# Where ScalarE's two PSUM copies stand in its order: one step earlier, ahead of the exponentials of the step that makes them

## The chip, the cores and the metric

The kernel runs on one core of a Trainium2 chip. The metric is device time in microseconds (us) of that core. "Before" is the median of 3 runs. A profile is one more execution, taken by the hardware profiler; its span runs from the first to the last instruction. Engines: PE (TensorE, with PEld for its weight loads), DVE (VectorE), ACT (ScalarE), POOL (GpSimd), SP (the DMA queue's own engine).

## The reference, cut to what matters

One transformer block over x of shape (4, 512, 128). The attention has 16 heads of 64 columns and 4 "nodes" per token and head. A router picks 2 nodes for each token, each node has its own causal softmax over its members with rotary positions counted inside the node, and the two results are mixed by the router's weights:

```python
logits = (x @ wr).reshape(B, N, H, K_NODES).transpose(0, 2, 1, 3)
tk_vals, tk_idx = jax.lax.top_k(logits, TOP_K)
tk_w = jax.nn.softmax(tk_vals, axis=-1)
for n in range(K_NODES):
    qr = q * c + _rotate_half(q) * s
    kr = k * c + _rotate_half(k) * s
    scores = jnp.einsum('bhid,bhjd->bhij', qr, kr) * SCALE
    scores = jnp.where(causal[None, None] & mk, scores, NEG)
    probs = jax.nn.softmax(scores, axis=-1)
    outs.append(jnp.einsum('bhij,bhjd->bhid', probs, v))
y = (tk_w[..., None] * gathered).sum(axis=3)
```

Behind it come the output projection, a gated residual, and a feed-forward part with one shared and seven routed experts. The change touches the attention alone.

## The kernel before, in words

All engines' programs are written out by hand, with semaphores between them. The attention is a pipeline over 64 heads (4 batches of 16) with four steps each, 256 steps in all. Step k is head n = k // 4 and row block s = k % 4; block s has 128 query rows and (s + 1) x 128 key columns, so the work grows from s = 0 to s = 3. I write (n, s) for a step. Each engine runs its own loop over k, and in it these pieces, in this order:

- PE (lines 1162 to 1187): `scores(k)`, two score tiles (one for each of the two nodes that a token takes part in) into PSUM banks 0 to 3; `flip(k + 2)`, three transposes of the rotated queries and keys into one of banks 4 to 6; `prob_rows(k - 4)`, s + 1 transposes of the mixed probabilities of an older step into the next of banks 4 to 6. At s = 2 of odd heads `values`; at s = 2 of some heads `project_value`, and of heads 10, 18, ... 58 `attention_rows` (32 matmuls). At s = 3 `project(n + 3)`, the next query and key projection.
- DVE (862 to 884): `row_max(k)`, the negated row maximum of the two score tiles; `weigh_b(k - 3)`, the second half of the mix into `acc`; `inverse_sums(k - 1)`, the reciprocal of the exponentials' row sums; at s = 0 and 1 `products` for the rotation of head n + 2; at s = 3 of heads 10, 18, ... 58 `residual`; and one piece of the angle work for a later span of 8 heads, among them `angle_product` (line 758), two long multiplies, at (n, 1) of heads 6, 14, ... 46 and at (n, 2) of heads 8, 16, ... 48 (and of early heads).
- ACT (553 to 570): `keep_qk(k + 1)` copies what `flip(k + 1)` left in PSUM to `QK`, where `scores(k + 1)` reads it; `move_pt(k - 5)` copies what `prob_rows(k - 5)` left in PSUM to `accT` (in `arena`), where `values` reads it; `weigh_a(k - 2)` is the first half of the mix; at s = 2 of heads 5, 10, 18, 26, 34, 42 and 50 `trigonometry` (two sines of 2048 columns between two loads of function tables); `exponentials(k)`, two exponentials with row sums; then at s = 2 `keep_y` or `keep_value`, which copy results of `values` and `project_value`.
- POOL (434 to 442): the rotation of the next heads in four parts, `split` at s = 1 of heads 4 to 51 (it halves weights for the feed-forward part), and `coefficients(k - 1)`, which needs `inverse_sums(k - 1)` and is needed by `weigh_a(k - 1)`. `flip` of a head needs its last rotation part (line 410).

Banks 4 to 6 are handed out by turns in PE's order (lines 233 to 248). A turn waits until the copy of the turn three before it is done:

```python
turns = [("t", 0), ("t", 1)]
for k in range(STEPS + 2 * TB):
    if k + 2 < STEPS:
        turns.append(("t", k + 2))
    if 0 <= k - 4 < STEPS:
        turns.append(("pt", k - 4))
```

So `prob_rows(k - 4)` waits for `keep_qk(k + 1)` (semaphore `t_ev`), beside `weigh_b(k - 4)` (semaphore `acc_done`), and `flip(k + 2)` waits for `move_pt(k - 6)`. `scores(k)` waits for `keep_qk(k)`, and at s = 0 and s = 3 for the exponentials two steps back, at s = 1 and 2 three steps back. `project(n + 3)` at (n, 3) waits for the `residual` of the same step where there is one (`x1_done`) and for the newest `keep_y`, at odd n that of (n, 2) (`y_ev`).

Of the kernel before, what the change touches and what calls it, by code (L numbers as in the profile page):

```python
# [19 lines left out]
STEPS = NH * TB  # L20
# [17 lines left out]
def block_kernel(nc, x, wq, wk, wv, wr, wo, w_router, w_up, w_gate, w_down, ws_up, ws_gate, ws_down,  # L38
                 c, wmod, inv_freq, out):
    ctx = ExitStack()  # L40
    with ctx:
# [199 lines left out]
        def turn_bank(what):  # L241
            return bank[4 + turn_of[what] % 3]
# [220 lines left out]
        def _(act):  # L463
# [25 lines left out]
            def keep_value(g):  # L489
                act.wait_ge(S["v_mm"], g + 1)  # L490
                act.activation(v_b[:, g % 3, :, :].rearrange("p t d -> p (t d)"), psM[:, 0:TB * HD], ACT.Copy
                               ).then_inc(S["v_ev"], 1)
# [8 lines left out]
            def trigonometry(j):  # L501

                sine, cosine = [trig[:, j % 2, i, :, :, :, :].rearrange("p h t s f -> p (h t s f)") for i in range(2)]
                act.wait_ge(S["ang_abs"], 2 * j + 2)
                act.activation(sine, sine, ACT.Sin).then_inc(S["trig_done"], 1)
                act.activation(cosine, cosine, ACT.Sin, scale=-1.0, bias=half_pi[:, 0:1]).then_inc(S["trig_done"], 1)
                act.preload_act_table(ACT.Exp)
# [3 lines left out]
            def keep_qk(i):  # L511
                n, tb = i // TB, i % TB
                act.wait_ge(S["t_done"], i + 1)
                act.activation(QK[:, n % 2, :, tb * P:(tb + 1) * P], turn_bank(("t", i))[:, 0:3 * P].rearrange("p (j t) -> p j t", j=3),  # L514
                               ACT.Copy).then_inc(S["t_ev"], 1)

            def move_pt(k):
                n, ib = k // TB, k % TB
                w = ib + 1
                act.wait_ge(S["pt_done"], k + 1)  # L520
                if n >= 3:
                    act.wait_ge(S["pv_done"], (n - 3) // 2 + 1)
                act.activation(accT[:, n % 3, 0:w, ib * P:(ib + 1) * P],  # L523
                               turn_bank(("pt", k))[:, 0:w * P].rearrange("p (j i) -> p j i", j=w), ACT.Copy).then_inc(S["pt_ev"], 1)

            def exponentials(k):
                w = (k % TB + 1) * P
                if k >= 3:
                    act.wait_ge(S["wa_done"], k - 2)
                if k >= 4:  # L530
                    act.wait_ge(S["acc_done"], k - 3)
                for e in range(2):
                    area = score_area(k, e)
                    act.wait_ge(S["negmax_done"], 2 * k + e + 1)
                    act.activation((expB if e else expA)[:, k % (4 if e else 3), 0:w], area, ACT.Exp,  # L535
                                   scale=1.0 if k % TB < 2 else -1.0, bias=negmax[k % 4][:, e:e + 1], accum_out=den[k % 4][:, e:e + 1]
                                   ).then_inc(S["exp_done"], 1)

            def weigh_a(k):
                w = (k % TB + 1) * P  # L540
                if k >= 4:
                    act.wait_ge(S["pt_done"], k - 3)
                act.wait_ge(S["coef_done"], k + 1)
                act.activation(acc[k % 4][:, 0:w], expA[:, k % 3, 0:w], ACT.Copy, scale=coef[k % 4][:, 0:1]  # L544
                               ).then_inc(S["wa_done"], 1)

            def keep_y(p):
                act.wait_ge(S["pv_done"], p + 1)
                if p >= PAIRS:
                    act.wait_ge(S["wo_mm"], p // (PAIRS // 2) - 1)  # L550
                act.activation(yT[:, p % PAIRS, :], psM[:, :], ACT.Copy).then_inc(S["y_ev"], 1)

            keep_qk(0)
            for k in range(STEPS + 2 * TB):
                n, s = k // TB, k % TB
                if k + 1 < STEPS:
                    keep_qk(k + 1)
                if 0 <= k - 5 < STEPS:
                    move_pt(k - 5)
                if 0 <= k - 2 < STEPS:  # L560
                    weigh_a(k - 2)
                if s == 2 and (n == 5 or n % SPAN == 2 and n >= SPAN) and n // SPAN + 1 < NH // SPAN:
                    act.preload_act_table(ACT.Sin)
                    trigonometry(n // SPAN + 1)
                if k < STEPS:
                    exponentials(k)
                if s == 2 and n % 2 == 1 and n >= 3:
                    keep_y((n - 3) // 2)
                if s == 2 and n % GROUP == 0 and n // GROUP + 1 < B * KV:
                    keep_value(n // GROUP + 1)  # L570
# [793 lines left out]
```

## Time and profile before

| | us |
|---|---|
| median of 3 runs | 1054.33 |
| lowest and highest run | 1050.91, 1055.22 |
| the profiled execution, its own time | 1050.22 |
| its span | 1048.4 |
| PE busy | 882.3 (84%) |
| DVE, ACT, POOL busy | 777.1, 741.1, 620.5 |

The attention's steps fill the stretch from about 89 to 876 us of the span. The feed-forward part follows and is not touched. From head 8 on the pipeline repeats every 8 heads, about 99 us, since the angles and sines are made for 8 heads at a time. Matmul ends are modelled by the profiler, so times on PE are good to about a tenth of a microsecond.

### The profile page before, as it was taken

The numbers are of one execution on the slowest core, as the hardware profiler recorded it, in microseconds if no ns is written. First come the engines' busy times: TensorE is split into PE (matmuls) and PEld (weight loads), VectorE is DVE, ScalarE is ACT, GpSimd is POOL, SyncE is SP. The second block draws the span as 40 slices with busy tenths as digits, with TensorE's granted clock in tenths as the row PEclk, the third lists the DMA queues.
The fourth block names the chain that finished last, engine by engine and source line by source line (L and its number), as shares of the span: only waits on it lengthen the run. The fifth ranks groups of instructions, "written<-read, shape, count | busy, mean of one in ns | idle before, by whom it ended". The sixth has DMA issues, their size and how long they took to land.

```text
span 1048.4 us, 18874 instructions
## 1 busy us (share of the span) xinstructions
PE 882.3 (84%) x5651; PEld 611.1 (58%) x5651; DVE 777.1 (74%) x1841; ACT 741.1 (71%) x2017; POOL 620.5 (59%) x872
## 2 busy tenths in 40 slices
PE   3508889989998998999899989998999996877883
PEld 2506556666666666666666666666767664644552
DVE  6797978967996798689778976895786765545443
ACT  3235798888788788887987788877888795533442
POOL 5108777767786787677677867785666540230232
PEclk9558999999999999999999999998999999878997
DMA  9000000000100000000010000000000032020003
GB/s 218 1 1 7 1 22 23 22 22 22 33 22 22 23 22 22 23 26 28 12 33 22 23 22 22 23 22 18 3 3 2 3 153 90 14 84 1 19 24 96
DMA packets 45602, 32.66 MB, mean 31 GB/s; under 512 B 8032, under 2 KB 43488, under 8 KB 45504
## 3 DMA queue, kind: packets, MB, share of 16 engines
q1 hardware_dynamic: 44288, 28.95, 9.8%
q0 software_dynamic: 1216, 2.51, 0.7%
q8 instruction: 49, 0.80, 0.3%
q14 instruction: 49, 0.40, 0.1%
HBM read 18.30 MB, written 12.36 MB: 29 GB/s over the span
## 4 chain that ended last, share of the span: by engine, by line
PE 62%; DVE 24%; ACT 6%; issue 5%; POOL 1%; DMA 1%; another core or an unknown queue 1%; ACTq 0%; DVEq 0%; SPq 0%; POOLq 0%
PE psum L1113 20%; PE psum L1135 7%; PE psum L1220 6%; PE psum L1127 6%; PE psum L1052 5%; DVE pcs L817 4%; PE psum L1098 4%; DVE arena L758 3%; PE psum L1118 3%; ACT probs L535 3%; DVE accs L846 2%; DVE psum L835 2%; PE psum L1156 2%; PE psum L1100 2%; PE psum L1115 2%
## 5 line engine op out<-in xcount | busy, mean ns | idle before, releaser
L1113 PE MATMUL psum<-QK 128*128 128x128 f32 (+3 forms) x1024 | 373.1, 450 | 0.1
L535 ACT ACTIVATE probs<-psum,negmax 128x128 f32<-128x128 f32 (+3 forms) x512 | 267.5, 531 | 104.7 <-DVE negmax L835 75.2
L391 POOL TENSOR_TENSOR R<-pcs 128x512 f32<-128x512 f32 x128 | 206.4, 1633 | 72.3 <-DVE pcs L817 72.3
L835 DVE CUSTOM_DVE_ANT_0 psum<-psum,causal 128x384 f32<-128x384 f32 (+1 forms) x256 | 157.0, 637 | 74.7 <-PE psum L1118 74.7
L1113 PEld LDWEIGHTS psum<-QK 128*128 128x128 f32 x1024 | 165.4, 194 | 44.1 <-issue 40.9
L417 POOL TENSOR_TENSOR coef<-rden,wslot 128x2 f32<-128x2 f32 x256 | 68.4, 267 | 177.7 <-DVE rden L841 177.7
L817 DVE TENSOR_TENSOR pcs<-psum,arena 128x512 f32<-128x512 f32 x256 | 162.0, 674 | 2.8 <-POOL R L391 2.8
L846 DVE SCALAR_TENSOR_TENSOR accs<-probs,coef,accs 128x128 f32<-128x128 f32 (+3 forms) x256 | 158.0, 617 | 1.0 <-ACT accs L544 1.0
L544 ACT ACTIVATE accs<-probs,coef 128x128 f32<-128x128 f32 (+3 forms) x256 | 148.9, 582 | 11.9 <-POOL coef L417 11.5
L1127 PE MATMUL psum<-ident,accs 128*128 128x128 f32 x640 | 115.9, 279 | 46.3 <-ACT QK L514 41.8
L514 ACT ACTIVATE QK<-psum 128x384 f32<-128x384 f32 x256 | 126.9, 496 | 13.0 <-PE psum L1100 12.8
L828 DVE TENSOR_REDUCE negmax<-psum 128x2 f32<-128x256 f32 (+1 forms) x128 | 70.8, 553 | 79.6 <-PE psum L1116 78.5
L523 ACT ACTIVATE arena<-psum 128x128 f32<-128x128 f32 (+3 forms) x256 | 115.6, 452 | 1.3 <-PE psum L1127 1.3
L1127 PEld LDWEIGHTS psum<-ident,accs 128*128 128x128 f32 x640 | 71.9, 141 | 71.3 <-issue 38.0
L1052 PE MATMUL psum<-w_qk,hT 128*128 128x128 f32 x512 | 73.3, 289 | 45.2 <-DVE pcs L817 27.6
L535 ACT ACTIVATION_READ_ACCUMULATOR probs<-psum,negmax 128x1 f32 x512 | 104.5, 204 | 0.0
L1098 PE MATMUL psum<-ident,R 128*128 128x128 f32 x512 | 101.0, 279 | 3.8 <-issue 2.9
L1052 PEld LDWEIGHTS psum<-w_qk,hT 128*128 128x128 f32 x512 | 66.4, 203 | 47.5 <-issue 44.1
L1098 PEld LDWEIGHTS psum<-ident,R 128*128 128x128 f32 x512 | 60.2, 143 | 54.7 <-issue 47.6
L1118 PE MATMUL psum<-mring 128*128 128x384 f16 (+1 forms) x256 | 90.2, 352 | 0.0
L1135 PE MATMUL psum<-arena,v_b 128*64 128x256 f32 (+3 forms) x512 | 76.0, 439 | 0.7 <-ACT arena L523 0.7
L458 POOL DMA_INDIRECT expert_rows<-probs,QK x22 | 21.0, 957 | 84.9 <-ACT probs L615 84.2
(206 smaller groups left out, 1524.1 us busy)
## 6 DMA issues: line engine op xcount, KB each, us to landing
weight_halves<-whl SPq DMA_DIRECT2D x48, 128.0 KB, 2.2
arena<-weight_halves SPq DMA_DIRECT2D x7, 768.0 KB, 7.2
wst<-in_L_ffn_w_up_dram SPq DMA_DIRECT2D x14, 128.0 KB, 2.5
wst<-in_L_ffn_w_gate_dram SPq DMA_DIRECT2D x14, 128.0 KB, 2.5
wst<-in_L_ffn_w_down_dram SPq DMA_DIRECT2D x14, 128.0 KB, 2.5
sorted_rows<-arena SPq DMA_DIRECT2D x1, 1430.0 KB, 11.6
QK<-sorted_rows SPq DMA_DIRECT2D x5, 260.0 KB, 4.4
x<-in_L_attn_x_dram SPq DMA_DIRECT2D x4, 256.0 KB, 4.6
```

The lines of the kernel that those rows point to most:

```text
L391: pool.tensor_tensor(R[u][:, :, :, 0:3:2, half * HALF:(half + 1) * HALF].rearrange("p t e j f -> p (t e) j f"), halves(pc, half), halves(p ...
L514: act.activation(QK[:, n % 2, :, tb * P:(tb + 1) * P], turn_bank(("t", i))[:, 0:3 * P].rearrange("p (j t) -> p j t", j=3), ACT.Copy).then_ ...
L535: act.activation((expB if e else expA)[:, k % (4 if e else 3), 0:w], area, ACT.Exp, scale=1.0 if k % TB < 2 else -1.0, bias=negmax[k % 4][ ...
L544: act.activation(acc[k % 4][:, 0:w], expA[:, k % 3, 0:w], ACT.Copy, scale=coef[k % 4][:, 0:1]).then_inc(S["wa_done"], 1)
L817: dve.tensor_tensor(dst[:, :, e, :].rearrange("p t (j f) -> p t j f", f=HALF), src, table.unsqueeze(2).to_broadcast([P, TB, 4, HALF]), ALU ...
L835: dve.tensor_tensor_reduce(score_area(k, e), score_area(k, e), causal[:, T - w:T], -1.0, 3e38, ALU.add, ALU.min, accum_out=negmax[k % 4][: ...
L846: dve.scalar_tensor_tensor(acc[k % 4][:, 0:w], expB[:, k % 4, 0:w], coef[k % 4][:, 1:2], acc[k % 4][:, 0:w], ALU.mult, ALU.add).then_inc(S ...
L1052: mm_ = pe.matmul(psM[:, tb * P:(tb + 1) * P], hT[:, b * T + tb * P:b * T + (tb + 1) * P], w_qk[:, h, :, :].rearrange("p j d -> p (j d)"), ...
L1098: pe.transpose(psT[:, e * P:(e + 1) * P], R[u][:, tb, e, 0:2, :].rearrange("p c d -> p (c d)"), ident[:, :])
L1113: pe.matmul(o, QK[:, u, e, rows], QK[:, u, 2, 0:w], start=True, stop=False)
L1127: mm_ = pe.transpose(psPT[:, jb * P:(jb + 1) * P], acc[k % 4][:, jb * P:(jb + 1) * P], ident[:, :])
L1135: mm_ = pe.matmul(psM[u * HD:(u + 1) * HD, jb * P:T], v_b[:, p // 2 % 3, jb, :], accT[:, (2 * p + u) % 3, jb, jb * P:T], start=(jb == 0), ...
```

## The change

ACT copies two tiles ahead of its loop in place of one, and in step k it then takes `keep_qk(k + 2)` and `move_pt(k - 4)`, which are the tiles that PE makes in that same step k, in place of `keep_qk(k + 1)` and `move_pt(k - 5)`, which PE made in step k - 1. Both stay ahead of `weigh_a(k - 2)`, `trigonometry` and `exponentials(k)`. No instruction is added or removed on any engine, and no other engine's order changes.

```diff
             keep_qk(0)
+            keep_qk(1)
             for k in range(STEPS + 2 * TB):
                 n, s = k // TB, k % TB
-                if k + 1 < STEPS:
-                    keep_qk(k + 1)
-                if 0 <= k - 5 < STEPS:
-                    move_pt(k - 5)
+                if k + 2 < STEPS:
+                    keep_qk(k + 2)
+                if 0 <= k - 4 < STEPS:
+                    move_pt(k - 4)
                 if 0 <= k - 2 < STEPS:
                     weigh_a(k - 2)
```

## Rows read from the trace of the kernel before

**Rows 1.** The page: busy time of the engines, and PE's costliest transposes with their idle time.

```profile
PE 882.3 (84%) x5651; PEld 611.1 (58%) x5651; DVE 777.1 (74%) x1841; ACT 741.1 (71%) x2017; POOL 620.5 (59%) x872
...
L1127 PE MATMUL psum<-ident,accs 128*128 128x128 f32 x640 | 115.9, 279 | 46.3 <-ACT QK L514 41.8
```

**Rows 2.** Windows: stretch, its length, busy PE, PEld, DVE, ACT, POOL, PEclk, DMA, GB/s.

```profile
89.00:120.00 31.00, 27.27 (x165) 18.91 (x163) 30.45 (x70) 22.60 (x72) 24.06 (x30) 1.00 0.02 6
...
398.25:497.20 98.95, 92.06 (x577) 62.93 (x577) 80.26 (x194) 82.60 (x234) 73.11 (x105) 1.00 0.08 24
497.20:597.70 100.50, 93.46 (x579) 64.63 (x579) 80.82 (x196) 82.79 (x234) 74.31 (x105) 0.98 0.08 23
```

**Rows 3.** Timeline of PE (start, us, operation, [idle before <-releaser]): three kinds of gap.

```profile
294.75 0.30 PE L1127 MATMUL psum<-ident,accs 128*128 128x128 f32 x1 [1.44 <-ACT QK L514]
...
366.75 0.63 PE L1127 MATMUL psum<-ident,accs 128*128 128x128 f32 x4 [1.85 <-ACT QK L514]
...
840.20 0.30 PE L1127 MATMUL psum<-ident,accs 128*128 128x128 f32 x1 [0.39 <-ACT QK L514]
```

**Rows 4.** Timeline of DVE, POOL and PE around the gaps at 294.75 and 366.75.

```profile
293.17 0.56 DVE L846 SCALAR_TENSOR_TENSOR accs<-probs,coef,accs 128x128 f32<-128x128 f32 x1
...
297.17 1.10 POOL L410 TENSOR_TENSOR ktoks<-R,kcod 128x256 f32<-128x256 f32 x1
...
298.68 0.38 PE L1098 MATMUL psum<-ident,R 128*128 128x128 f32 x2
...
365.26 0.75 DVE L846 SCALAR_TENSOR_TENSOR accs<-probs,coef,accs 128x512 f32<-128x512 f32 x1
...
369.10 0.42 DVE L828 TENSOR_REDUCE negmax<-psum 128x2 f32<-128x256 f32 x1 [0.34 <-PE psum L1116]
```

**Rows 5.** Timeline of all engines around the sines of head 34, steps (34, 2) and (34, 3).

```profile
507.56 1.16 POOL L410 TENSOR_TENSOR ktoks<-R,kcod 128x256 f32<-128x256 f32 x1
...
508.63 0.49 ACT L514 ACTIVATE QK<-psum 128x384 f32<-128x384 f32 x1
...
509.26 0.52 PE L1127 MATMUL psum<-ident,accs 128*128 128x128 f32 x3
...
509.70 1.28 ACT L563 ACT_TABLE_LOAD   x1
...
516.12 0.58 ACT L535 ACTIVATE probs<-psum,negmax 128x384 f32<-128x384 f32 x1
...
517.38 0.17 DVE L841 RECIPROCAL rden<-den 128x2 f32<-128x2 f32 x1 [0.88 <-ACT probs L535]
...
517.61 0.50 ACT L523 ACTIVATE arena<-psum 128x384 f32<-128x384 f32 x1
...
517.88 0.63 PE L1127 MATMUL psum<-ident,accs 128*128 128x128 f32 x4 [2.04 <-ACT QK L514]
...
518.18 0.69 DVE L858 TENSOR_TENSOR x<-psum,x 128x512 f32<-128x512 f32 x1
...
519.01 1.13 PE L1052 MATMUL psum<-w_qk,hT 128*128 128x128 f32 x8 [0.51 <-DVE x L858]
...
519.71 0.52 ACT L514 ACTIVATE QK<-psum 128x384 f32<-128x384 f32 x1
```

**Rows 6.** Timeline of head 5's step with sines: keep_y, and the projection behind it.

```profile
156.50 0.60 ACT L551 ACTIVATE yT<-psum 128x512 f32<-128x512 f32 x1
...
158.08 1.06 PE L1052 MATMUL psum<-w_qk,hT 128*128 128x128 f32 x8
```

**Rows 7.** Timeline of a head without special work: steps (19, 3) to (20, 2).

```profile
332.86 0.60 PE L1127 MATMUL psum<-ident,accs 128*128 128x128 f32 x4
...
335.91 0.16 DVE L841 RECIPROCAL rden<-den 128x2 f32<-128x2 f32 x1
...
338.09 0.92 POOL L410 TENSOR_TENSOR ktoks<-R,kcod 128x256 f32<-128x256 f32 x1
...
339.12 0.41 PE L1098 MATMUL psum<-ident,R 128*128 128x128 f32 x2
```

## The prediction, made before the change was run

> **What bounds the kernel now.** I read the page first, then its groups of instructions, then PE's timeline for gaps, then the other engines around each kind of gap. On the page PE is busy for 84% of the span and no other engine for more than 74% [rows 1], and in a settled period of 8 heads PE works 92.06 of 98.95 us [rows 2], so about 6.9 us in 99 are to be had there. One group holds nearly all that this change can reach: PE's probability transposes (line 1127) lost 46.3 us in all, 41.8 of them to ACT's copy of the flips, line 514 [rows 1]. That is the wait of `prob_rows(k - 4)` for `keep_qk(k + 1)`, which stands on ACT behind the exponentials of step k - 1. In the timeline these gaps come in four kinds. **A**: 2.04 us at (n, 3) of heads 10, 18, ... 50, six times, beside ACT's sines, with 0.51 us more at the projection right behind [rows 5]. **B**: 1.85 us at (n, 3) of heads 6, 14, ... 46, six times, and **C**: 1.44 us at (n, 0) of heads 9, 17, ... 49, six times [rows 3], both behind DVE's angle multiplies. And smaller sums: four gaps of 0.3 to 0.4 us late in the attention (one in [rows 3]), and what is left of the 41.8 us, about 8, in the first six heads.
>
> **The change part by part.** Nothing is added and no DMA moves: 256 flip copies and 256 probability copies are each issued one step earlier on ACT. PE's wait for `keep_qk(k + 1)` is then met before the exponentials of step k - 1, so the wait itself goes at A, B and C. The question is what is late next. The price is on ACT: `weigh_a(k - 2)`, the sines, the exponentials, `keep_y` and `keep_value` of step k now stand behind a wait for PE's `flip(k + 2)` and `prob_rows(k - 4)`, which PE makes only after `scores(k)`. Who waits for those exponentials: DVE's `inverse_sums(k)` and all that DVE has behind it, and through it POOL's coefficients and rotation.
>
> *B and C.* `prob_rows` also needs DVE's `weigh_b`. At C that ended at 293.17 + 0.56 = 293.73, at B at 365.26 + 0.75 = 366.01 [rows 4], so PE can start at most 1.0 and 0.7 us earlier than it did [rows 3]. That is the upper bound. What it keeps of it is set by the next wait: in the following head PE flips a new head, which needs POOL's last rotation part. After C that ended at 298.27 and PE's flip began at 298.68 [rows 4]; POOL hangs on DVE, which C does not speed up, so of 1.0 us about 0.3 is kept. After B, DVE stood idle for PE only 0.34 us [rows 4], so that much at least moves forward, and the rest is between 0.3 and 0.7; I take 0.5, the middle. B: 6 x 0.5 = 3.0 us less. C: 6 x 0.3 = 1.8 us less. Bounds from 0 to 10.2 us together.
>
> *A.* Before, ACT was free for its copies at 508.63 and reached the sines' table load at 509.70, 1.07 us for the two copies and `weigh_a` [rows 5]. After, the probability copy must wait for PE's transposes of the same step, which ended at 509.78, since PE's flip in front of them waited for POOL until 508.72 [rows 5]. Two of the three ACT operations then still follow, some 0.8 us of the 1.07, so the load begins near 510.6, 0.9 us later, and with it the sines and the exponentials, which began at 516.12 [rows 5]. These exponentials are on the path: DVE's reciprocal waited 0.88 us for them, the residual follows it, and PE's projection waited for the residual until 519.01 [rows 5]. So `prob_rows` no longer waits at 517.88, but the projection waits 0.9 us longer, until 519.9. The two gaps of 2.04 and 0.51 us become one of about 3.4. A: 6 x 0.9 = 5.4 us more. It could be 0 if the projection were free, and no gain, since the residual ends last either way.
>
> *Head 5* has sines and no residual, and the largest of the early gaps. There the projection needs `keep_y`, which ended at 157.10 with the projection at 158.08 [rows 6]; `keep_y` stands behind the same exponentials, so the wait changes its name and nothing is won: 0 (bounds: 2.0 us less, the wait that A shows, to the 0.9 more of A's later exponentials [rows 5]).
>
> *The first heads.* From 89 to 120 us DVE works 30.45 of 31.00 us [rows 2], so PE's gaps there cost nothing and their end gives nothing: 0 (at most PE's whole idle time there, 31.00 - 27.27 = 3.7 us less). *The late heads*, from 52 on, have no `split` on POOL; four gaps such as the 0.39 us at 840.20 [rows 3] make 1.5 us less (bounds 0 and twice that, with the tenths that stand at other transposes).
>
> *A plain head.* POOL's rotation ended at 339.01 and PE flipped at 339.12 [rows 7], so a plain head with `split` is bound by POOL at (n, 2), and PE's being earlier at (n, 1) is worth nothing. POOL's chain starts from DVE's reciprocal for (n - 1, 3), at 335.91, which is 2.45 us behind the end of PE's transposes at 333.46 [rows 7]. After, ACT must fit the copy, `weigh_a` and both exponentials into that time. The same three took from 517.61 to 519.71 in head 34 [rows 5]; with 0.1 us for a copy that is a quarter wider, 0.1 for the exponentials' end and 0.1 for the signal this is 2.4 us. So it just fits: 0, and it is the place where the change can turn bad (third rival).
>
> *The clock.* Three settled periods were granted the full clock, the last of them in 98.95 us, and three a little less, the first of them 0.98, in 100.50 us [rows 2]: one fall of the clock to its lower level, behind a gap of kind A or B, cost some 1.55 us. Longer gaps at A should bring more falls and shorter ones at B fewer; I take two more, 3.1 us (bounds: two fewer, 3.1 less, to four more, 6.2). The Trainium skill says ("TensorE: Matmul & The Clock Gate", "What's actually happening") that the default state is throttled and activity releases the throttle. By that rule alone a longer idle stretch at each of the six A gaps loses the clock each time, which is the upper end just given; the trace had full clock through three of its A gaps [rows 2].
>
> *Sum*: 5.4 - 3.0 - 1.8 - 1.5 + 3.1 = +2.2 us against the profiled execution's 1050.22, whose median of runs is 4.1 higher. I put the same difference on the median: 1054.33 + 2.2, that is 1056.5 us.
>
> **The rivals.** *One, the whole wait is won.* The copy that PE waits for starts sooner and no other wait is near, so all 41.8 us [rows 1] go and the time is 1012.5. (The Trainium skill, "Perfetto Trace Analysis", "Optimization Strategy", advises just that: find the gaps on the engine that matters and make the dependency that blocks them start sooner.) Against it stand the floors at `weigh_b`, at the residual and at POOL [rows 4, 5]. Chance 0.03. *Two, B and C give their full bounds and A is neutral*: PE's lead is kept because POOL and DVE find slack in the plain heads. Then 10.2 + 1.5 + about 2 in the first heads, some 13.7 us less: 1040.6. For it: DVE is idle 18 us in a period [rows 2]. Against it: POOL's end is 0.4 us off PE's flip [rows 4]. Chance 0.15. *Three, slower:* in plain heads the exponentials of (n - 1, 3), now behind PE's transposes, end later than the 2.45 us allow. From there every bit goes through the reciprocal and POOL's coefficient, split and rotation to PE's flip, in each of the 48 heads with `split`. It decides from 0.05 us on, my margin; at 0.2 us a head it costs 48 x 0.2 = 9.6 us: 1056.5 + 9.6 = 1066. For it: the margin is as small as the reading of modelled ends allows. Against it: in head 34 nothing in that stretch of ACT waited, so 2.4 us is its full length. Chance 0.22. That the change does not do what it says (the copies still behind exponentials) I exclude: the order on ACT is the program's.
>
> **How the numbers follow.** The forecast has 0.60. A measurement of this kernel can tell about 0.5%, that is 5.3 us, from no change: from 1049.1 to 1059.6. Forecast and its own bounds lie mostly inside; I give 0.52 to the same, 0.20 to faster (both first rivals and a little of the forecast's lower bounds), 0.28 to slower (the third rival and the clock's upper end). The range leaves out the first rival and the worst of the third: from 1040, which holds the second, to 1068.
>
> **What would show it.** Right: the 41.8 us behind line 514 at PE's probability transposes are nearly gone; at B and C a shorter gap stands there behind DVE line 846; at A the projection (line 1052) waits some 3 us for the residual (line 858), in six places, where it waited 0.5; the table load of head 34 starts 0.9 us later relative to PE's flip. The plain head keeps its length, with POOL's line 410 ending just ahead of PE's flip. ACT shows new waits for PE at lines 514 and 523. Wrong: a settled period shorter by more than 2 us at the same clock (then DVE and POOL were not the next to be late), or plain heads longer by 0.1 us or more, with DVE's reciprocal waiting for ACT (then the third rival).

## The result, and the profile after

| | before | after |
|---|---|---|
| median of the runs, us | 1052.86 (32 runs) | 1061.03 (32 runs) |
| lowest and highest run | 1049.60, 1058.29 | 1051.13, 1063.32 |
| the profiled execution: own time, span | 1050.22, 1048.4 | 1058.9, 1057.2 |

The ratio is 1.0056, with a 95% interval of 1.0040 to 1.0073: slower by some 5.9 us, just over the 0.5% that the prediction took as the bound of what can be told. It is also the ratio of the two means; the medians lie 8.2 us apart, since the runs of after come in groups: eight of the 32 lie between 1051 and 1054 us, as fast as before, 21 between 1060 and 1063.4, three between. So 5.9 us is what this mixture of runs cost, and few single runs cost just that.

From the changed kernel's page: the busy line, then the groups for PE's projection, probability transposes and flips and for ACT's two copies (line numbers behind the changed loop are one higher than before).

```profile
PE 882.3 (83%) x5651; PEld 624.5 (59%) x5651; DVE 776.7 (73%) x1841; ACT 730.6 (69%) x2017; POOL 618.5 (59%) x872
...
L514 ACT ACTIVATE QK<-psum 128x384 f32<-128x384 f32 x256 | 128.1, 500 | 126.5 <-PE psum L1101 126.2
...
L1053 PE MATMUL psum<-w_qk,hT 128*128 128x128 f32 x512 | 76.8, 299 | 67.0 <-DVE pcs L818 27.2
L1128 PE MATMUL psum<-ident,accs 128*128 128x128 f32 x640 | 113.3, 275 | 16.0 <-DVE accs L847 15.6
...
L523 ACT ACTIVATE arena<-psum 128x128 f32<-128x128 f32 (+3 forms) x256 | 115.5, 452 | 6.3 <-PE psum L1128 6.3
...
L1099 PE MATMUL psum<-ident,R 128*128 128x128 f32 x512 | 102.0, 282 | 15.7 <-issue 15.7
```

PE's projection and flips on the page of before:

```profile
L1052 PE MATMUL psum<-w_qk,hT 128*128 128x128 f32 x512 | 73.3, 289 | 45.2 <-DVE pcs L817 27.6
...
L1098 PE MATMUL psum<-ident,R 128*128 128x128 f32 x512 | 101.0, 279 | 3.8 <-issue 2.9
```

The change did what it says. PE's wait at the probability transposes fell from 46.3 us [rows 1] to 16.0, and behind what is left stands VectorE's weighing, not ScalarE's copy. But PE's projection now waits 67.0 us, where it was 45.2, and its flips 15.7, where it was 3.8. So 30 us went from one row, and 22 and 12 came back in two others.

The timeline of after: PE alone at head 5, in a plain head, and at kinds B and C, then PE, ACT and DVE at head 34 (the answer to rows 5):

```profile
157.24 0.98 PE L1053 MATMUL psum<-w_qk,hT 128*128 128x128 f32 x3 [3.70 <-issue]
...
343.28 0.30 PE L1099 MATMUL psum<-ident,R 128*128 128x128 f32 x1 [0.18 <-issue]
370.14 0.33 PE L1128 MATMUL psum<-ident,accs 128*128 128x128 f32 x1 [1.09 <-DVE accs L847]
396.23 0.33 PE L1128 MATMUL psum<-ident,accs 128*128 128x128 f32 x1 [0.79 <-DVE accs L847]
...
513.90 0.41 PE L1099 MATMUL psum<-ident,R 128*128 128x128 f32 x2 [0.62 <-issue]
514.25 0.49 PE L1128 MATMUL psum<-ident,accs 128*128 128x128 f32 x3
514.84 0.49 ACT L523 ACTIVATE arena<-psum 128x384 f32<-128x384 f32 x1
515.63 1.28 ACT L564 ACT_TABLE_LOAD   x1
520.74 0.60 PE L1128 MATMUL psum<-ident,accs 128*128 128x128 f32 x4
522.04 0.58 ACT L535 ACTIVATE probs<-psum,negmax 128x384 f32<-128x384 f32 x1
523.31 0.17 DVE L842 RECIPROCAL rden<-den 128x2 f32<-128x2 f32 x1 [1.73 <-ACT probs L535]
524.11 0.69 DVE L859 TENSOR_TENSOR x<-psum,x 128x512 f32<-128x512 f32 x1
524.94 1.97 PE L1053 MATMUL psum<-w_qk,hT 128*128 128x128 f32 x8 [3.60 <-DVE x L859]
```

Read it upwards from the last line. PE is through with the transposes of 520.74 at 521.34 and stands until 524.94, because the residual (524.11) ran only then. The residual is queued behind the reciprocal on VectorE; the reciprocal waits 1.73 us for the exponentials (0.88 before); and these follow the sines, whose table load now comes 1.38 us behind the start of PE's transposes (514.25 to 515.63; before, 509.26 to 509.70, that is 0.44). At B and C shorter gaps are left, behind the weighing.

Windows of after: five periods of eight heads (the answer to rows 2), then from the last head's row maxima to the last values, and from there to the end. The columns are those of rows 2.

```profile
202.00:301.80 99.80, 91.76 (x578) 64.61 (x576) 80.46 (x195) 81.17 (x235) 73.67 (x105) 0.98 0.08 23
301.80:401.90 100.10, 91.88 (x580) 64.46 (x578) 80.55 (x195) 81.28 (x235) 73.62 (x105) 0.98 0.08 23
401.90:502.70 100.80, 92.73 (x578) 65.59 (x576) 80.53 (x195) 81.11 (x235) 73.29 (x105) 0.97 0.08 23
502.70:602.80 100.10, 92.00 (x578) 64.62 (x576) 80.52 (x195) 81.24 (x235) 73.62 (x105) 0.98 0.08 23
602.80:703.80 101.00, 92.94 (x578) 65.55 (x576) 80.54 (x195) 81.20 (x235) 73.38 (x105) 0.97 0.08 23
...
871.80:881.80 10.00, 7.66 (x44) 6.11 (x42) 3.81 (x10) 4.92 (x12) 0.39 (x2) 0.83 0.00 0
881.80:1057.20 175.40, 120.91 (x911) 80.80 (x911) 84.18 (x181) 65.52 (x127) 38.04 (x39) 0.85 0.15 45
```

The same two last stretches of before:

```profile
868.80:876.00 7.20, 5.78 (x42) 4.47 (x40) 3.72 (x10) 4.84 (x12) 0.56 (x2) 1.00 0.00 0
876.00:1048.40 172.40, 119.49 (x911) 79.05 (x911) 84.23 (x181) 65.83 (x127) 37.80 (x39) 0.87 0.15 45
```

The clock's column counts 1.00 for the higher of its two levels, 2.4 GHz; less is a mean with the lower, 1.2 GHz. No period of after has the full clock; before, three had it, one of them in [rows 2]. The stretch behind the last head is 2.8 us longer. The feed-forward, whose instructions are the same, is 3.0 us longer in this profile; in the profiles of all the kernels below it lies between 171.6 and 176.7 us, in no order with what was changed, so I do not count those 3.0 us to the change.

The attention itself is best read head by head, as the time from one head's first row maximum of step 3 to the next head's. For head 26, which has sines, these are two VectorE rows of each kernel's timeline, before:

```profile
415.43 0.70 DVE L835 CUSTOM_DVE_ANT_0 psum<-psum,causal 128x512 f32<-128x512 f32 x1 [2.19 <-PE psum L1118]
...
430.41 0.70 DVE L835 CUSTOM_DVE_ANT_0 psum<-psum,causal 128x512 f32<-128x512 f32 x1 [1.99 <-PE psum L1118]
```

and after:

```profile
418.64 0.70 DVE L836 CUSTOM_DVE_ANT_0 psum<-psum,causal 128x512 f32<-128x512 f32 x1 [2.18 <-PE psum L1119]
...
436.72 0.70 DVE L836 CUSTOM_DVE_ANT_0 psum<-psum,causal 128x512 f32<-128x512 f32 x1 [1.85 <-PE psum L1119]
```

That is 14.98 and 18.08 us. The period from head 14 on, worked out in this way (the fifth value is the sines head, number 18):

```
head       14    15    16    17    18    19    20    21
before   11.27 13.01 11.20 13.57 14.97 10.39 12.00 12.33
after    11.01 12.91 10.73 13.55 17.21 10.37 11.91 12.34
```

B (head 14) and C (head 16 to 17) gain, the plain heads stay, and the sines head loses 2.24 us. In the six sines heads after has 17.06 to 18.19 us where before has 14.97 four times, 16.32 and 17.71: 10.9 us more in all. These are lengths in one profile of each kernel.

### The profile page after: what moved, and what is told of

The parts are those of the page before. It is cut to its first block, busy times and chain, and to the rows that moved or that the text cites. A ratio compares the mean times of both kernels' runs of the same rounds, so it can differ in the third digit from the quotient of the medians.

```text
span 1057.2 us, 18874 instructions
## 1 busy us (share of the span) xinstructions
PE 882.3 (83%) x5651; PEld 624.5 (59%) x5651; DVE 776.7 (73%) x1841; ACT 730.6 (69%) x2017; POOL 618.5 (59%) x872
## 4 chain that ended last, share of the span: by engine, by line
PE 57%; DVE 26%; issue 7%; ACT 7%; another core or an unknown queue 1%; DMA 1%; POOL 0%; ACTq 0%; DVEq 0%; SPq 0%; POOLq 0%
PE psum L1114 18%; PE psum L1136 7%; PE psum L1221 6%; PE psum L1053 5%; DVE pcs L818 5%; PE psum L1128 4%; PE psum L1099 4%; DVE accs L847 4%; DVE arena L759 3%; PE psum L1119 3%; DVE psum L836 2%; DVE negmax L829 2%; PE psum L1101 2%; PE psum L1116 1%; ACT probs L535 1%
## 5 line engine op out<-in xcount | busy, mean ns | idle before, releaser
L1114 PEld LDWEIGHTS psum<-QK 128*128 128x128 f32 x1024 | 168.6, 197 | 47.1 <-issue 43.6
L1053 PE MATMUL psum<-w_qk,hT 128*128 128x128 f32 x512 | 76.8, 299 | 67.0 <-DVE pcs L818 27.2
L1128 PE MATMUL psum<-ident,accs 128*128 128x128 f32 x640 | 113.3, 275 | 16.0 <-DVE accs L847 15.6
L535 ACT ACTIVATION_READ_ACCUMULATOR probs<-psum,negmax 128x1 f32 x512 | 116.2, 227 | 0.0
L1099 PE MATMUL psum<-ident,R 128*128 128x128 f32 x512 | 102.0, 282 | 15.7 <-issue 15.7
L1053 PEld LDWEIGHTS psum<-w_qk,hT 128*128 128x128 f32 x512 | 69.4, 211 | 69.5 <-issue 66.1
L1128 PEld LDWEIGHTS psum<-ident,accs 128*128 128x128 f32 x640 | 77.8, 141 | 21.3 <-DVE accs L847 20.0
L1101 PE MATMUL psum<-ident,ktoks 128*128 128x128 f32 x256 | 71.0, 277 | 0.0
```

What stands on the lines that cost most here:

```text
L1053: mm_ = pe.matmul(psM[:, tb * P:(tb + 1) * P], hT[:, b * T + tb * P:b * T + (tb + 1) * P], w_qk[:, h, :, :].rearrange("p j d -> p (j d)"), ...
L1099: pe.transpose(psT[:, e * P:(e + 1) * P], R[u][:, tb, e, 0:2, :].rearrange("p c d -> p (c d)"), ident[:, :])
L1114: pe.matmul(o, QK[:, u, e, rows], QK[:, u, 2, 0:w], start=True, stop=False)
L1128: mm_ = pe.transpose(psPT[:, jb * P:(jb + 1) * P], acc[k % 4][:, jb * P:(jb + 1) * P], ident[:, :])
```

## The experiments

Ratios are to the kernel before, with 95% intervals. "Sines head" is the length just described; "period" is eight heads with one sines head. The change itself: 1.0056, period 99.8 to 101.0 us. The diffs are shortened: `sines_step` and `sines_head` stand for the test that picks the seven heads with sines, and text in brackets for the lines it describes.

### Where it is lost: three ways to take the sines out of it

**Copies behind the exponentials at the seven sines steps only.**

```diff
-                keep_qk(k + 2); move_pt(k - 4)
+                if not sines_step: keep_qk(k + 2); move_pt(k - 4)
                 weigh_a(k - 2)
                 ...
                 exponentials(k)
+                if sines_step: keep_qk(k + 2); move_pt(k - 4)
```

> The change, but at the seven steps with sines the two copies go behind the exponentials, as before the change; everywhere else they stay ahead. Theory: the change loses at the sines, since there the sines and the exponentials behind them wait for this step's probability rows on PE, and the project of that head waits 3.6 us for the residual where before it was 2.0 us at the probability rows. Then the 3.6 us gaps go back to about 2.0 us, each sines head is 0.9 us and more shorter, and with the gains of 0.42 and 0.48 us in the two heads around it kept the ratio to the kernel before is 0.994 to 0.999. Rival 1, the loss lies in the 48 plain heads (exponentials too late for the reciprocal, the coefficient and the flip): the ratio stays at 1.004 to 1.007. Rival 2, the loss lies behind the last head (2.3 us there, 3.0 us in the feed-forward): the ratio falls only to 1.002 to 1.004.

Measured: 0.9958 (0.9922 to 0.9994). The wait is back at the probability transposes, 1.74 us in each of six heads, two of them here:

```profile
316.03 0.41 PE L1136 MATMUL psum<-ident,accs 128*128 128x128 f32 x2 [1.74 <-ACT QK L514]
414.95 0.41 PE L1136 MATMUL psum<-ident,accs 128*128 128x128 f32 x2 [1.73 <-ACT QK L514]
```

Undoing the change at seven steps of 256 turns a loss of 5.9 us into a gain of about 4 by the ratio (four of the 12 runs lie at 1038 to 1041 us, seven at 1050 to 1053). The interval leaves out both rivals of this run: the loss is at the sines.

**Both kernels without the sines of the loop** (those of heads 8 to 63, whose scores are then of other numbers), so that only the other heads compare.

```diff
-                    act.preload_act_table(ACT.Sin)
-                    trigonometry(n // SPAN + 1)
+                    (two Copy activations of one column, with the same semaphore)
```

> The kernel before without the sines of spans 1 to 7: in their place two copies of one column, and no table loads (the tables of these spans stay angles, so the scores of heads 8 to 63 are of other numbers). Only to be compared with the changed kernel cut in the same way. All theories: the seven waits of 2.0 to 3.5 us at the sines go and the falls of the clock with them: 12 to 25 us less, ratio 0.976 to 0.989.

> The changed kernel with the same cut: no sines of spans 1 to 7, no table loads. Theory: without the sines the change only gains: 6 x 0.42 and 6 x 0.48 us and some 1.5 us in the late heads, less 2.3 us behind the last head, so 3 to 7 us faster than the kernel before with the same cut (its ratio is lower by 0.003 to 0.007). Rival, the plain heads lose by late exponentials: the same or slower than the kernel before with the same cut, by up to 6 us.

Measured: 0.9862 (0.9837 to 0.9887) without the change and 0.9812 (0.9787 to 0.9837) with it, medians 1037.38 and 1032.70: 4.7 us faster. One period of each, without and with the change:

```profile
283.60:381.30 97.70, 91.59 (x578) 62.92 (x577) 80.20 (x195) 76.55 (x233) 73.72 (x105) 1.00 0.08 24
```

```profile
284.40:381.20 96.80, 90.39 (x579) 63.14 (x578) 80.42 (x195) 75.33 (x233) 73.59 (x105) 1.00 0.08 24
```

The same work in 1.0 us less a period head by head (97.75 and 96.76; the windows are rounded), at the same clock: 0.8 at B and C, the rest a tenth or less in other heads. The plain heads do not lose, so the prediction's third rival is out.

**The residual ahead of the reciprocal**, on VectorE, with the sines as they are.

```diff
                 weigh_b(k - 3)
+                if s == 3 and n % (H // 2) == 2 and n > H // 2 and n < NH:
+                    residual(n // (H // 2) - 1)
                 inverse_sums(k - 1)
                 products(n + 2, s)
-                if s == 3 and n % (H // 2) == 2 and n > H // 2 and n < NH:
-                    residual(n // (H // 2) - 1)
```

> The change, with VectorE's residual moved ahead of the reciprocal of the step before, in the six heads that have both; nothing else moves. Theory: the project of these heads waits 3.6 us only because the residual stands behind that reciprocal, which waits for the exponentials behind the sines; moved, the residual runs as soon as the row maxima and the weighing are through, 1.8 us earlier, and the gap falls to about 1.8 us. With 6 x 1.8 = 11 us less, or somewhat less if PE then waits elsewhere, the ratio is 0.993 to 0.998. Rival: PE must wait for these exponentials anyway, at the next scores or probability rows, so the gap only moves: ratio 1.003 to 1.007.

Measured: 0.9877 (0.9853 to 0.9901), more than expected. The projection's wait and one period:

```profile
417.42 0.35 PE L1053 MATMUL psum<-w_qk,hT 128*128 128x128 f32 x1 [1.72 <-DVE x L859]
```

```profile
292.80:389.60 96.80, 90.28 (x578) 63.04 (x578) 80.54 (x195) 80.94 (x235) 73.52 (x105) 1.00 0.08 24
```

The gap fell by 1.9 us as foreseen, PE waits nowhere else for it, and the full clock came back too, which the expectation had left out. The sines head takes 14.04 us, nearly as without sines (13.94), and the period is within 0.1 us of that of the kernel without them. So the chain is sines, exponentials, reciprocal, residual, projection, and one exchanged pair on VectorE cuts it.

Is that gain the change's, or was it there before? The same edit on the kernel before:

> The kernel before, with the residual ahead of the reciprocal of the step before, as in the run on the changed kernel. Theory: before the change this place is covered: PE waits 2.0 us at the probability rows for ACT's copy, and then only 0.5 us for the residual; moving it wins that 0.5 us in six heads at most: ratio 0.996 to 1.000. So the 3.6 us wait was made by the change, which took away the wait in front of it. Rival: the residual's place costs as much before the change as after it: ratio 0.987 to 0.993.

Measured: 0.9941 (0.9913 to 0.9968). By its middle a larger gain than the 0.5 us in six heads that I had taken as the limit, and a smaller one than the rival's, though the interval reaches into both. There the projection no longer waits, while the 2.03 us at the transposes stay; a sines head takes 13.95 to 14.34 us at full clock for 14.97, and the periods at full clock are 98.0 to 98.3. So a part of the residual's cost was in the kernel before. But with this edit in both, the change is worth 0.9941 to 0.9877, nearly 7 us, where without it it costs 5.9: most of the 3.6 us wait appeared when the wait in front of it went.

### What it costs: the clock

**Work for PE in the gap**: 26 transposes of the identity into a free bank, read by nobody.

```diff
+                    if sines_head:
+                        wait_turn(pe, ("t", k + 3))
+                        for i in range(26):
+                            pe.transpose(turn_bank(("t", k + 3))[:, 0:P], ident[:, :], ident[:, :])
                     project(n + 3)
```

> The change, with 26 transposes of the identity into a free bank of the turn, ahead of the wait for the residual in each of the seven sines heads: about 2.9 us of work in a gap of 3.6 us, whose results nobody reads. Theory: the granted clock falls after each of these gaps, because PE stood idle in it, and each fall costs 1.0 to 1.4 us; with PE at work the seven falls go, and the ratio is 0.996 to 1.000 with the gaps' length as in the change (project waiting for the residual, the rest of 3.6 us behind the dummies). Rival, the falls have another cause, or cost nothing on the path: ratio 1.004 to 1.007, and as many stretches below full clock as in the change.

Measured: 0.9982 (0.9959 to 1.0005). PE at head 34, and two periods:

```profile
520.16 0.60 PE L1128 MATMUL psum<-ident,accs 128*128 128x128 f32 x4
520.60 3.00 PE L1188 MATMUL psum<-ident 128*128 128x128 f32 x26
524.36 1.13 PE L1053 MATMUL psum<-w_qk,hT 128*128 128x128 f32 x8 [0.77 <-DVE x L859]
```

```profile
198.80:297.50 98.70, 93.26 (x605) 66.00 (x604) 80.61 (x196) 81.37 (x235) 73.73 (x105) 1.00 0.08 24
297.50:396.10 98.60, 93.16 (x604) 65.92 (x603) 80.50 (x196) 81.30 (x235) 73.64 (x105) 1.00 0.08 24
```

The projection starts as late as in the change, and eight projection matmuls end in 1.13 us instead of 1.97: nothing differs but the clock. The period is 98.6 or 98.7 us at 1.00, where the change takes 99.8 to 101.0, so a fall costs 1.1 to 2.4 us, and idle time on PE is what brought it. In the sines head: 15.76 us with the dummies, 14.97 before, 17.06 to 18.19 with the change. So 0.8 us is the later residual, and 1.3 to 2.4 us is the clock. (At head 5 the dummies missed: PE waits there for another semaphore ahead of them, they began after a gap of 3.71 us and only added work.)

### Which of the two copies

**Only the flips' copy moved**; the probability rows of step k - 5 are still copied at step k.

```diff
+            keep_qk(1)
...
-                keep_qk(k + 1)
+                keep_qk(k + 2)
                 move_pt(k - 5)
```

> Only the flips' copy is moved ahead; the probability rows of step k-5 are copied at step k as before. Theory: the wait at the probability rows came from the flips' copy, so the 41.8 us there go as with the whole change and the gains of the two heads are kept; at the sines ACT waits for the flip, but no longer for the probability rows behind it, so they begin 0.3 to 0.5 us earlier than with the change, and the project still waits about 3.1 us for the residual. Ratio 1.000 to 1.004. Rival, the copy of the probability rows is what does the harm (exponentials held by this step's rows in every head): ratio 0.992 to 0.998. Rival, neither half alone removes the wait: L1127 idle stays above 40 us and the ratio is 1.000.

Measured: 1.0025 (1.0000 to 1.0051). PE's idle time at the probability transposes is 15.0 us on its page, so the flips' copy alone removes the wait. At the sines this half is no better (3.50 us instead of 3.60; I had expected 3.1: ACT still waits for PE's flip, which waits for GpSimd). What it saves is behind the last head, from the row maxima to the last values:

```profile
874.10:881.30 7.20, 5.76 (x43) 4.46 (x41) 3.71 (x10) 4.82 (x12) 0.56 (x2) 1.00 0.00 0
```

7.2 us at full clock, as before, where the change takes 10.0 at 0.83. There the copy of the probability rows holds back the last exponentials, and PE's output rows wait for all of these. Not all of it is saved: head 62, just ahead of this stretch, takes 11.31 us with the flips' copy alone and 10.66 in the change.

**The changed kernel once more**, for a second profile.

> The changed kernel once more, for a second profile: its 34 runs lie in groups, near 1053.5, 1056 to 1059, 1060.9 and 1062.5 us, and the mean clock doesn't order them (0.936, 0.931, 0.927, 0.938). Theory: the groups differ by where PE stands idle at the sines, in the tail of the attention or in the feed-forward, and a second profile in another group shows in which of the three. Rival: the groups differ in the start-up or in the end of the kernel, in DMA times, which the change doesn't touch.

Measured: 1054.99 us. Against the first profile the span is 3.9 us shorter: the stretch behind the last head takes 8.3 us instead of 9.9 (at full clock), the feed-forward 173.6 instead of 175.4, the start-up, up to the first of these row maxima in head 0, 1.4 us less, and heads 0 to 8 0.8 us less; heads 8 to 63 take 1.7 us more (679.1 and 677.4). So all three places and the start-up move. One and the same head differs, too: head 10 takes 17.06 us in the first profile and 18.38 in the second, head 42 18.19 and 17.18, so the price of a fall is not fixed by the program alone. There is no profile of a run in the groups at 1061 and 1063 us, and what sets them apart stays open.

### A version that beats both

**The sines behind the exponentials of their step.**

```diff
-                if sines_step: act.preload_act_table(ACT.Sin); trigonometry(n // SPAN + 1)
                 exponentials(k)
                 keep_y, keep_value
+                if sines_step: act.preload_act_table(ACT.Sin); trigonometry(n // SPAN + 1)
```

> The change, with the sines moved behind the step's exponentials instead of ahead of them. Theory: what hurts is that reciprocal, residual and project stand behind exponentials that stand behind the sines (6.4 us from the first table load to the second's end); with the exponentials first, the project waits about 1.8 us instead of 3.6 and the next step's copies absorb the sines: ratio 0.990 to 0.997. Rival: the copies of the next step, now behind the sines, hold PE at the flips and probability rows for as long: ratio 1.002 to 1.010, with a new gap of 2 us or more at the flip or at the probability rows in the step after the sines.

Measured: 0.9857 (0.9831 to 0.9883), a larger gain than expected. The projection's gap and one period:

```profile
417.08 0.35 PE L1053 MATMUL psum<-w_qk,hT 128*128 128x128 f32 x1 [1.78 <-DVE x L859]
```

```profile
291.60:389.20 97.60, 90.52 (x579) 63.06 (x578) 80.47 (x195) 81.10 (x235) 73.55 (x105) 1.00 0.08 24
```

The gap is halved and the clock stays full; no gap of 2 us stands in the next step. The same edit on the kernel before:

> The kernel before, without the change, with the sines moved behind the step's exponentials. Theory: it is the change's order that lets the sines move at a profit, since the flip that PE needs next is copied ahead of them; before, that copy would stand behind the sines, and the probability rows of the next step wait for it longer than the 2.0 us of now: ratio 1.000 to 1.010, with a wait for ACT's QK of 3 us or more in the sines heads. Rival: moving the sines is what gains, whatever the order of the copies: ratio 0.988 to 0.994.

Measured: 1.0119 (1.0070 to 1.0168), its middle beyond the theory's range, whose upper end lies inside the interval; and the wait is the one that the theory named:

```profile
332.93 0.45 PE L1127 MATMUL psum<-ident,accs 128*128 128x128 f32 x1 [3.63 <-ACT QK L514]
435.12 0.45 PE L1127 MATMUL psum<-ident,accs 128*128 128x128 f32 x1 [3.63 <-ACT QK L514]
```

The copy that PE needs next then stands behind the sines. Moving the sines pays only when that copy has gone ahead of them, which is what the change does.

**The same, with the copies behind the exponentials in the last four steps.**

> The change with the sines behind the exponentials (as in the earlier run), and in the last four steps (head 63) with the two copies behind the exponentials too. Theory: behind the last head the exponentials of its last step start 1.5 us after the row maxima instead of at once, because the copy ahead of them waits for PE's probability rows, and the output rows of PE wait for all exponentials; with the copies behind them the output rows start at about 2.8 us after the last head's row maximum instead of 3.9, and the ratio is 0.983 to 0.986, 1 us below that of the sines' move alone. Rival: the copies, now late, hold the last probability rows and the last values instead: ratio 0.985 to 0.988 and the last values no earlier.

Measured: 0.9829 (0.9785 to 0.9872). ACT's first exponential and PE's output rows behind head 63:

```profile
857.86 0.69 ACT L535 ACTIVATE probs<-psum,negmax 128x512 f32<-128x512 f32 x1 [1.14 <-DVE negmax L844]
...
859.81 2.84 PE L1153 MATMUL psum<-w_o,yT 128*128 128x128 f32 x24
```

With the row maximum at 856.99 the output rows start 2.8 us later; in the change it is 3.9 (871.87 to 875.77). The stretch to the last values is 7.1 us, against 8.3 with the sines' move alone. But these 1.2 us are moved and not won: head 62, up to that row maximum, takes 11.86 us where the sines' move alone has 10.66, because the old wait for the flips' copy is back in the steps whose copies went behind the exponentials:

```profile
851.02 0.41 PE L1136 MATMUL psum<-ident,accs 128*128 128x128 f32 x2 [1.34 <-ACT QK L514]
```

From head 62's first row maximum to the last values both kernels take 19.0 us (11.86 + 7.1, 10.66 + 8.3). By the traces, then, the last values come no earlier, as the rival said, and the intervals of the two ratios overlap.

**And the residual ahead of its step's row maxima.**

> As the run before it, and the residual goes ahead of the row maxima of its step, so that it starts when the output rows' products are through. Theory: the project's remaining wait of 1.78 us in seven heads goes; a part comes back one step later at the probability rows, which wait for ACT's weighing behind the sines. 0.5 to 1.5 us less in each of seven heads: ratio 0.975 to 0.983. Rival: all of it comes back one step later, or the row maxima and so the exponentials are late by as much: ratio 0.983 to 0.987.

Measured: 0.9805 (0.9766 to 0.9843), median 1033.05, the lowest ratio here, though its interval overlaps those of the two runs with the sines moved. The ratio lies in the expected range, but the reason is only partly the one given. A period still takes 97.6 us, because the wait comes back one step on, as the rival said:

```profile
515.53 0.30 PE L1136 MATMUL psum<-ident,accs 128*128 128x128 f32 x1 [1.26 <-ACT QK L514]
...
518.13 0.41 PE L1136 MATMUL psum<-ident,accs 128*128 128x128 f32 x2 [0.65 <-ACT QK L514]
```

Only from head 56 to 63 (one residual, no sines) are 2.0 us won: 79.5 us where the previous run's kernel took 81.6. By periods the best order was the change with the residual moved and the sines left (96.8).

## Why the prediction was right or wrong, point by point

The forecast, +2.2 us and "same", had its sign right and its size too small: +5.9 by the ratio, at the very edge between "same" and slower, and inside the range. That it came so near is partly luck: gains that were put at nothing or too low (the first heads, the late heads, a tenth in many others) stand against losses that were left out (head 5, the stretch behind the last head). Step by step:

- **The wait at the probability transposes goes, and others are late next**: right at A, B and C. The 41.8 us behind line 514 are gone. Winning them whole (first rival) was prevented by the floors that the prediction named.
- **B and C**: right together. Forecast 0.8 us a period, measured 0.8 in the pair without sines, where other heads give another 0.2. B is smaller than forecast (0.25 us in head 14 and 0.1 in the next, for 0.5) and C larger (0.47 for 0.3).
- **A**: right in mechanism and size. Forecast +0.9 us each and a gap of about 3.4; measured +0.8 at full clock and 3.60. The residual was indeed what ends last; the prediction did not ask how little would free it.
- **Plain heads**: right, within 0.1 us (10.39 to 10.37, 12.00 to 11.91, 12.33 to 12.34). The flip's gap behind GpSimd is 0.18 us. The third rival, with its 9.6 us, did not happen.
- **The first heads**: forecast 0, measured 1.2 us less over heads 0 to 4. VectorE's 30.45 of 31 us [rows 2] made me call them covered; the cover was not whole. **The late heads**: forecast 1.5 us less, measured 2.0.
- **The clock: the term that was mis-sized.** Forecast two more falls, +3.1 us. The price of one, 1.55, lies inside the measured 1.1 to 2.4. Their number was wrong: all six A heads lost the clock, where before three stretches did, and head 5 and the stretch behind the last head lost it as well. In the six A heads the falls cost 104.8 us in all less 6 x 15.76, that is 10.3; before, they cost 93.9 less 6 x 14.97, 4.1, and another 1.7 behind head 38: +4.5 there. Head 5 took 18.81 us for 16.02, mostly clock by its window (0.86 from 144 to 168 us, 1.00 before), where the prediction gave 0; the last stretch adds 1.6. Together up to 8.9 us, beyond the upper bound of 6.2. I had discounted a fall at every A gap because A gaps of before had passed at full clock (four did, at heads 10, 18, 26 and 34), but those were of 2.0 us and not of 3.6. The Trainium skill says ("TensorE: Matmul & The Clock Gate", "What's actually happening") that the default state is throttled and activity releases the throttle. The trace agrees at the six A gaps, with 0.97 or 0.98 in every period; but not every long gap lost the clock: at head 5 of before PE stood idle for 3.51 us at 1.00.
- **Behind the last head: missed.** The prediction ended its sum with the late heads. There, ACT's last exponentials now wait for PE's transposes, and the output rows for the exponentials: 1.2 us on the path (8.3 us without a fall, 7.1 before) and the fall.

The sum with the terms measured in the two profiles: -1.2 (first heads) + 2.8 (head 5) + 4.8 (A) - 6.0 (B and C, with the tenths in the heads around them) - 2.0 (late heads) + 4.5 (clock at A and B) + 2.8 (behind the last head) = +5.7 us. With 0.2 of start-up and 3.0 of the feed-forward it is 8.9, where the two spans differ by 8.8. The 5.9 of the ratio is over all runs, which scatter by up to 12 us, so that the sum of two single profiles comes within 0.2 of it is partly luck.

## What to carry to other kernels

When a copy is moved ahead of long work on an engine, look at who waits at the far end of that long work: here the sines, started 0.9 us later, held a residual that a single exchange of two instructions on another engine could have freed, and without that exchange the whole move was a loss. A rearrangement has to be costed to the end of its loop, since the last iteration has other neighbours than the middle ones; and a stretch that got shorter has to be measured together with the one ahead of it, as the time may only have moved there. And where two short waits become one long one, count the clock as a cost of its own: here it came to up to 8.9 us, and the longer path at the sines and behind the last head to 6.0.

## What the runs showed of the hardware that was not expected

The length of a gap does not alone decide whether the granted clock falls. With the copies undone at the sines, gaps of 1.74 us went with 0.98 in each period:

```profile
288.60:387.60 99.00, 92.09 (x579) 64.54 (x578) 80.57 (x196) 81.43 (x235) 73.73 (x105) 0.98 0.08 24
```

while the kernel before passed gaps of 2.04 us at 1.00 in three periods (one of them in [rows 2]), and 3.51 us at head 5 at 1.00 (window from 144 to 168 us). The sines' move passed 1.78 us six times, and 2.65 us at head 5, at 1.00; the kernel with the lowest ratio has the same 2.65 us at head 5 and 0.93 there. What else decides was not settled. In the six later sines heads every gap of 3.5 us and more lost the clock: in the change, with the flips' copy alone, and with the sines moved in the kernel before.
